# The first convolution of a two-layer kernel, from f32 products to three f16 products of halves

## What was changed

The pixels and the taps of the first convolution are split in two f16 halves, and each f32 product becomes three f16 products (high by high, low pixels by high taps, high pixels by low taps). ScalarE now scales the pixels by a table of each group (with the mean subtracted), and a second ScalarE instruction rounds a chunk to its high half; GpSimd subtracts that to get the low half. The f32 chunk has two buffers where it had four, so a load waits for the subtraction two chunks earlier. The bands hold the two halves of a tap beside each other, and GpSimd builds both in one f32 product. VectorE writes the two halves of the taps, and its evacuation multiplies by one factor and adds a level made once for each unit. The mean, scale and hidden tables of a group come from DRAM, where the statistics block stores them.

```diff
+        dve.wait_ge(consts_loaded, 16 * 12)
+        dve.tensor_reduce(most["up"][:], w2rot[:], AX.X, ALU.max)
+        link(dve.tensor_reduce(most["down"][:], w2rot[:], AX.X, ALU.min))
+        link(dve.tensor_scalar(most["down"][:], most["down"][:], -1.0, None, ALU.mult))
+        link(dve.tensor_tensor(most["up"][:], most["up"][:], most["down"][:], ALU.max))
...
-    xt = [sb(f"xt{k}", [H, XB, W]) for k in range(XCHUNKS)]
-    band0 = [sb(f"band0_{i}", [H, QB * K0, W0]) for i in range(2)]
+    xt = [sb(f"xt{i}", [H, XB, W]) for i in range(XT)]
+    x_hi = [sb(f"x_hi{k}", [H, XB, W], F16) for k in range(XCHUNKS)]
+    x_lo = [sb(f"x_lo{k}", [H, XB, W], F16) for k in range(XCHUNKS)]
+    band0 = [sb(f"band0_{i}", [H, QB * K0, W0, 2], F16) for i in range(2)]
     wmix = sb("wmix", [C, B * K0 * K0])
-    wrow = [sb(f"wrow{i}", [H, B * K0 * K0]) for i in range(2)]
+    wrow = [sb(f"wrow{i}", [H, B * K0 * K0, 2], F16) for i in range(2)]
+    HI, LO = 1, 0
+    table = [sb(f"table{i}", [H, TABLES, B]) for i in range(2)]
+    hidden = [sb(f"hidden{i}", [C, B]) for i in range(2)]
+    w2 = [sb(f"w2_{i}", [C, GC * K0 * K0]) for i in range(2)]
+    level = [sb(f"level{i}", [H, B]) for i in range(2)]
...
         def load(v, k):
-            need(sp, conv0_quad, QUADS * (v.u - 1) + XB // QB * (k + 1))
+            need(sp, x_low, XCHUNKS * v.u + k + 1 - XT)
             src = d["x_rows"][bass.ds(v.u, 1), :, XB * k:XB * (k + 1), :]
-            sp.dma_start(xt[k][:], src.rearrange("a h b w -> h (a b) w")).then_inc(x_loaded[k], 16)
+            sp.dma_start(xt[k % XT][:], src.rearrange("a h b w -> h (a b) w")).then_inc(x_loaded[k % XT], 16)
+
+        def load_tables(v):
+            need(sp, evac0_even, QUADS // 2 * GC * (v.group - 1))
+            need(sp, evac0_odd, QUADS // 2 * GC * (v.group - 1))
+            row = d["tables"][bass.ds(GC * v.group, 1), :]
+            sp.dma_start(table[v.gslot][:].rearrange("p i b -> p (i b)"),
+                         bass.AP(row.tensor, row.offset, [[0, H], [1, TABLES * B]],
+                                 runtime_checks=row.runtime_checks)).then_inc(table_in[v.gslot], 16)
+            sp.dma_start(w2[v.gslot][:], d["w2rot"][:, bass.ds(GC * K0 * K0 * v.group, GC * K0 * K0)]
+                         ).then_inc(hidden_in[v.gslot], 16)
+            sp.dma_start(hidden[v.gslot][:], d["hidden"][bass.ds(v.group, 1), :, :].rearrange("a c b -> (a c) b")
...
-            b = Unit(turn, j - 1)
+            b, w = Unit(turn, j - 1), Unit(turn, j + 5)
+            if o.real and o.c == 0:
+                load_tables(o)
             if n.real:
                 load_taps(n)
+            if w.real:
+                load(w, 3)
             if a.real:
                 halo_copies(a, 2)
                 halo_copies(a, 3)
@@ -511,15 +579,14 @@
                 store(b)
             if o.real:
                 load(o, 0)
-                load(o, 1)
             if n.real:
                 halo_copies(n, 0)
             if o.real:
-                load(o, 2)
+                load(o, 1)
             if n.real:
                 halo_copies(n, 1)
             if o.real:
-                load(o, 3)
+                load(o, 2)
...
-        def centre(v, k):
-            need(act, x_loaded[k], 16 * (v.u + 1))
-            for b in range(XB):
-                ins = nc.scalar.activation(xt[k][:, b, :], xt[k][:, b, :], ACT.Identity,
-                                           bias=t["negmean"][:, bass.ds(B * v.group + XB * k + b, 1)])
-            ins.then_inc(centred, 1)
+        def scale_x(v, k):
+            need(act, x_loaded[k % XT], 16 * (XCHUNKS // XT * v.u + k // XT + 1))
+            need(act, table_in[v.gslot], 16 * (v.turn + 1))
+            x = xt[k % XT]
+            for i in range(XB):
+                b = XB * k + i
+                ins = nc.scalar.activation(x[:, i, :], x[:, i, :], ACT.Identity, bias=table[v.gslot][:, 1, b:b + 1],
+                                           scale=table[v.gslot][:, 0, b:b + 1])
+            ins.then_inc(scaled, 1)
+
+        def high_x(v, k):
+            need(act, scaled, XCHUNKS * v.u + k + 1)
+            need(act, conv0_quad, QUADS * (v.u - 1) + XB // QB * (k + 1))
+            nc.scalar.activation(x_hi[k][:], xt[k % XT][:], ACT.Copy).then_inc(x_high, 1)
...
             if a.real:
                 pair(a, 4, a)
             if w.real:
-                centre(w, 2)
+                high_x(w, 1)
+                scale_x(w, 2)
             if a.real:
                 for k in (6, 7):
                     high(a, k)
+            if w.real:
+                high_x(w, 2)
             if n.real:
                 if j % GC == GC - 1:
                     root(n)
                 normalise(n, 0)
                 normalise(n, 1)
+            if w.real:
+                scale_x(w, 3)
+            if n.real:
                 pair(n, 0, n)
             if w.real:
-                centre(w, 3)
+                high_x(w, 3)
             if o.real:
-                centre(o, 0)
+                scale_x(o, 0)
             if n.real:
                 pair(n, 2, n)
             if o.real:
-                centre(o, 1)
+                high_x(o, 0)
+                scale_x(o, 1)
...
+        def low_x(v, k):
+            need(pool, x_high, XCHUNKS * v.u + k + 1)
+            nc.gpsimd.tensor_tensor(x_lo[k][:], xt[k % XT][:], x_hi[k][:], ALU.subtract).then_inc(x_low, 1)
 
         def band(v, q):
             need(pool, wrow_copied, v.u + 1)
             need(pool, conv0_quad, QUADS * v.u + q - 1)
             n = QB * K0
             shape = [H, n, P0, K0]
-            taps = wrow[v.slot][:, q * n * K0:(q + 1) * n * K0].rearrange("p (n j) -> p n j", j=K0)
-            nc.gpsimd.tensor_tensor(band0[q % 2][:].rearrange("p n (a j) -> p n a j", j=K0),
+            both = wrow[v.slot][:].rearrange("p n t -> p (n t)").bitcast(F32)
+            taps = both[:, q * n * K0:(q + 1) * n * K0].rearrange("p (n j) -> p n j", j=K0)
+            band = band0[q % 2][:].rearrange("p n h t -> p (n h t)").bitcast(F32)
+            nc.gpsimd.tensor_tensor(band.rearrange("p (n a j) -> p n a j", n=n, j=K0),
                                     t["mask0"][:].rearrange("p (a j) -> p a j", j=K0).unsqueeze(1).broadcast_to(shape),
                                     taps.unsqueeze(2).broadcast_to(shape), ALU.mult).then_inc(band0_built, 1)
...
                     band(w, q)
-                if q == 3 and o.real:
+                if q in (1, 3, 5) and w.real:
+                    low_x(w, q // 2 + 1)
+                if q == 5 and o.real:
                     mix(o)
+            if o.real:
+                low_x(o, 0)
 
...
-            dve.tensor_copy(wrow[v.slot][:], pw[:, 0:B * K0 * K0]).then_inc(wrow_copied, 1)
-
+            hi, lo = (wrow[v.slot][:, :, part] for part in (HI, LO))
+            dve.tensor_copy(hi, pw[:, 0:B * K0 * K0]).then_inc(wrow_high, 1)
+            need(dve, wrow_high, v.u + 1)
+            dve.tensor_tensor(lo, pw[:, 0:B * K0 * K0], hi, ALU.subtract).then_inc(wrow_copied, 1)
+
+        def set_level(v):
+            need(dve, table_in[v.gslot], 16 * (v.turn + 1))
+            need(dve, evac0_odd, QUADS // 2 * (v.u - 1))
+            dve.tensor_scalar(level[v.slot][:], table[v.gslot][:, 2, :], t["biasb"][:, bass.ds(v.u, 1)], None,
+                              ALU.add).then_inc(level_set, 1)
...
-            mean = t["negmean"][:, bass.ds(B * v.group + QB * q, QB)].unsqueeze(2).broadcast_to([H, QB, W])
-            dve.scalar_tensor_tensor(x1row[v.slot][:, QB * q:QB * (q + 1), :], p0[q % 2][:], t["biasb"][:, bass.ds(v.u, 1)],
-                                     mean, ALU.add, ALU.subtract).then_inc(evac0_done, 1)
+            rows = level[v.slot][:, QB * q:QB * (q + 1)].unsqueeze(2).broadcast_to([H, QB, W])
+            dve.scalar_tensor_tensor(x1row[v.slot][:, QB * q:QB * (q + 1), :], p0[q % 2][:], t["unscale"][:, 0:1],
+                                     rows, ALU.mult, ALU.add).then_inc((evac0_even, evac0_odd)[q % 2], 1)
...
                 if i == 5 and o.real:
                     copy_wrow(o)
+                if i == 6 and o.real:
+                    set_level(o)
...
-            need(pe, centred, XCHUNKS * v.u + q // 2 + 1)
+            need(pe, x_low, XCHUNKS * v.u + q // 2 + 1)
             need(pe, band0_built, QUADS * v.u + q + 1)
-            need(pe, evac0_done, QUADS * v.u + q - 1)
+            need(pe, (evac0_even, evac0_odd)[q % 2], QUADS // 2 * v.u + q // 2)
+            hi, lo = (x[QB * q // XB] for x in (x_hi, x_lo))
             for b in range(QB):
-                image = xt[QB * q // XB][:, (QB * q + b) % XB, :]
-                for k, dx in enumerate((1, 0, 2)):
-                    a, e = max(0, 1 - dx), W - max(0, dx - 1)
-                    ins = nc.tensor.matmul(p0[q % 2][:, b, a:e], band0[q % 2][:, b * K0 + dx, 0:H],
-                                           image[:, a + dx - 1:e + dx - 1], start=k == 0, stop=k == 2)
```

(95 more changed lines are left out.)

## The program it belongs to

```python
def reference(x, w1, gamma, beta, running_mean, running_var, w2, b2, bias, diff_metric):
    # x: (32, 96, 128, 128) f32; _gn: group norm in 32 groups of 3 channels
    # layer 0: a depthwise 3x3 convolution, its weights computed for each sample from the pooled pixels
    x = x + _L0_conv_ref(_gn(x), w1, gamma, beta, running_mean, running_var, w2, b2, bias)
    # layer 1: a depthwise 9x9 convolution, its weights a diffusion kernel of each channel
    x = x + _L1_conv_ref(_gn(x), diff_metric)
    return x

def _dynamic_weight(x, w1, gamma, beta, running_mean, running_var, w2, b2):
    h1 = jnp.mean(x, axis=(2, 3)) @ w1.T
    h1 = (h1 - running_mean) * jax.lax.rsqrt(running_var + BN_EPS) * gamma + beta
    return (jax.nn.sigmoid(h1) @ w2.T + b2).reshape(x.shape[0], DIM, K, K)
```

## Where the time went without the edit

| | before |
|---|---|
| median of 3 runs | 4560.57 us (4559.28 to 4564.36) |
| profiled execution: time, span | 4557.05 us, 4555.3 us |
| mean granted TensorE clock | 0.992 |
| busy share of the span: PE, DVE, ACT, POOL | 85%, 76%, 41%, 56% |
| from 1000 to 3000 us: PE, DVE, ACT, POOL busy | 1956.7, 1492.3, 945.2, 1279.2 us |
| DMA over the span | 68.4% of 16 engines, 182 GB/s |

### One profiled run, no edit

One profiled execution on the slowest core, in us unless ns is written; L12 is line 12 of the kernel. 1 busy time (PEld: TensorE's weight loads), 2 busy tenths in 40 slices (PEclk: granted clock), 3 DMA queues, 4 the chain that ended last, 5 costly groups with the idle time before them and its releaser, 6 DMA issues.

```text
span 4555.3 us, 119878 instructions
## 1 busy us (share of the span) xinstructions
PE 3886.2 (85%) x42978; PEld 3716.9 (82%) x42978; DVE 3443.2 (76%) x4865; ACT 1879.6 (41%) x4652; POOL 2539.8 (56%) x919
## 2 busy tenths in 40 slices
PE   0000489999999999999999999999999999999986
PEld 0000389999999999999999999999999999999985
DVE  8999677777777777777777777777777777777773
ACT  0000144544444454444444444444444444444432
POOL 1000386666666666666666666666666666666640
PEclk9999999999999999999999999999999999999998
DMA  9999336766666666666776666666766667666766
GB/s 398 428 428 428 139 90 143 167 159 162 152 162 157 159 154 162 161 160 152 165 165 157 161 154 166 158 158 151 165 158 158 153 164 165 157 162 152 163 144 155
DMA packets 667137, 830.25 MB, mean 182 GB/s; under 512 B 75600, under 2 KB 641584, under 8 KB 641872
## 3 DMA queue, kind: packets, MB, share of 16 engines
q1 hardware_dynamic: 666224, 820.69, 68.4%
q10 hardware_dynamic: 224, 0.70, 0.0%
HBM read 430.40 MB, written 202.03 MB: 139 GB/s over the span
## 4 chain that ended last, share of the span: by engine, by line
PE 72%; SPq 8%; DMA 3%; issue 3%; DVE 1%; ACT 1%; DVEq 0%; ACTq 0%
PE p L780 40%; PE p L822 24%; PE pt L790 6%; SPq L483 4%; DMA halo_top<-tile_lo 2%; DMA xt<-in_x_dram 2%; SPq L498 1%; PE pw L770 1%; SPq L475 1%; SPq L495 1%; ACT xt L535 0%; ACT tile_hi L558 0%; DVE tile_lo L711 0%; SPq L469 0%; DVE x1row L641 0%
## 5 line engine op out<-in xcount | busy, mean ns | idle before, releaser
L611 POOL TENSOR_TENSOR band<-mask,wrow 128x1548 f32<-128x1548 f32 x768 | 2461.1, 3206 | 1349.3 <-PE p L780 1330.0
L780 PE MATMUL p<-xt,band 128*128 128x127 f32 (+1 forms) x18432 | 2248.9, 279 | 15.4 <-ACT xt L535 8.3
L780 PEld LDWEIGHTS p<-xt,band 128*128 128x128 f32 x18432 | 2120.3, 192 | 23.1 <-ACT xt L535 11.9
L711 DVE TENSOR_TENSOR tile_lo<-pt,tile_hi 128x512 f16<-128x512 f32 x768 | 510.1, 687 | 804.1 <-ACT tile_hi L558 737.7
L822 PE MATMUL p<-taps_hi,tile_hi 128*128 128x192 f16 (+2 forms) x4224 | 1023.9, 247 | 84.8 <-DMA halo_top<-tile_lo 74.0
L535 ACT ACTIVATE xt<-xt,negmean 128x128 f32<-128x128 f32 x3072 | 937.2, 391 | 360.4 <-DMA xt<-in_x_dram 360.4
L558 ACT ACTIVATE tile_hi<-pt 128x512 f16<-128x512 f32 x768 | 444.4, 591 | 1431.3 <-PE pt L790 1430.9
L822 PE MATMUL p<-taps_lo,tile_hi 128*128 128x192 f16 (+2 forms) x4224 | 1020.4, 246 | 0.0
L822 PE MATMUL p<-taps_hi,tile_lo 128*128 128x192 f16 (+2 forms) x4224 | 982.4, 245 | 0.0
L650 DVE STREAM_TRANSPOSE strip<-x1row 128x1024 f32<-128x1024 f32 x384 | 877.2, 2284 | 0.0
L822 PE MATMUL p<-taps_bottom,halo_bottom 96*128 96x48 f16 (+2 forms) x4224 | 741.6, 186 | 0.0
(11 more groups left out here) (109 smaller groups left out, 1253.1 us busy)
## 6 DMA issues: line engine op xcount, KB each, us to landing
piece<-in_x_dram SPq DMA_DIRECT2D x96, 2048.0 KB, 22.1
xt<-in_x_dram SPq DMA_DIRECT2D x384, 512.0 KB, 5.2
out_dram<-strip SPq DMA_DIRECT2D x384, 512.0 KB, 7.3
halo_bottom<-tile_hi SPq DMA_DIRECT2D x768, 80.0 KB, 2.2
halo_top<-tile_hi SPq DMA_DIRECT2D x768, 80.0 KB, 2.1
halo_bottom<-tile_lo SPq DMA_DIRECT2D x384, 80.0 KB, 2.1
halo_top<-tile_lo SPq DMA_DIRECT2D x384, 80.0 KB, 2.1
taps_hi<-padded_taps SPq DMA_DIRECT2D x96, 124.0 KB
```

The lines of the kernel that those rows point to most:

```text
L611: nc.gpsimd.tensor_tensor(band0[q % 2][:].rearrange("p n (a j) -> p n a j", j=K0), t["mask0"][:].rearrange("p (a j) -> p a j", j=K0).unsqu ...
L711: dve.tensor_tensor(tile_lo[:, tiles_of(f), 0:H], pt[f % 2][:], tile_hi[:, tiles_of(f), 0:H], ALU.subtract).then_inc(lo_done, 1)
L780: ins = nc.tensor.matmul(p0[q % 2][:, b, a:e], band0[q % 2][:, b * K0 + dx, 0:H], image[:, a + dx - 1:e + dx - 1], start=k == 0, stop=k == 2)
```

## On the chip

The kernel now needs 11.6% more time.

The change made the kernel slower: 5088.66 us median (5081.81 to 5097.33, 4 runs) against 4560.34 us, a ratio of 1.1158 with a 95% interval of 1.1137 to 1.1178. The profiled execution has a span of 5082.7 us.

What follows compares the result with a forecast made beforehand. TensorE was taken to bound the kernel (35.1 us per channel), GpSimd as second limit (34.9); with 1.5 to 2 us of stalls about 36.9 us, 3.4 less over some 94 channels, 320 us: 4,240 us, range 4,100 to 4,430.

Steps and rivals of the forecast that it cites:

- TensorE's own gain: First convolution: a quad's 36 f16 products take 2.1 us in place of 2.78, 5.2 us less per channel.
- The strongest way to slower: Band halves read as gapped weights, load not hidden: 0.116 us per product, 11 us more per channel, some 5,600 us.
- GpSimd's added work: Four subtractions of about 2.1 us, 8.5 us per channel, on top of 26.4 us for bands and mix: 34.9 us.
- I allow 1.5 to 2 us of such stalls: TensorE and GpSimd waiting for each other with two buffers, and the DMA queue's fourth load: 1.5 to 2 us per channel.
- ScalarE and VectorE gain under 6 us of work per channel and keep room: Added work on these two engines: under 6 us per channel, with room kept.
- The load ahead of the halo copies: DMA queue: the fourth chunk's load stands before the halo copies and waits for a subtraction; within the 1.5 to 2 us stalls.

Runs made afterwards that it cites:

- two moves of instructions: Changed kernel with the mix issued behind the fourth band instead of the sixth and the fourth chunk's load put behind the halo copies: 4987.13 us, ratio 1.0936.

## Looking back

### Why the prediction was wrong

It forecast 4,240 us and a faster kernel; measured were 5089 us. The main cause of the outcome is idle time of TensorE at its hand-overs, the places where it waits for what another engine or the DMA queue makes in program order, while no engine was full (GpSimd was busy for 75% of the main loop): TensorE's idle time rose from 0.9 to 8.6 us per channel of 46.4, and with three hand-overs repaired (four f32 pixel buffers in place of two, the mix of the taps issued two bands and a subtraction earlier, VectorE's operations for the level and the scale no longer waiting for GpSimd) the kernel took 4639 us, 449 of the 528 us lost, with the same products, bands and subtractions.

- **TensorE's own gain: right.** Forecast were 2.1 us for a quad of 36 f16 products in place of 2.78; measured 2.01 at full clock. The strongest way to slower, band halves with a gap not hidden as weights at 0.116 us per product, didn't happen: 0.056 us, and a load took 98 ns where one without the gap takes 96.
- **GpSimd's added work: right in size.** Forecast 2.1 us for a subtraction, measured 2.138; bands unchanged at 3206 ns. With seven eighths of the subtraction left out on top of the three repairs the time fell by 142 us, in one run, and TensorE's wait for the group's variance by 108.5 us, since VectorE's operations ahead of it no longer waited for GpSimd.
- **"I allow 1.5 to 2 us of such stalls": the step that failed.** The stalls are 8.6 us of idle time per channel, not 2. Four waits make most of it in the whole run: halo copies 278.6 us (74.0 before), the mix 252.3 us (none before), the normalised rows 153.5 us (6.3 before), the group's mean 82.7 us (2.3 before). The mix was in the diff and was priced only as 0.7 us of work, not as an instruction that now stands behind two more bands and three subtractions on an engine in order, with TensorE waiting for it in every channel.
- **"ScalarE and VectorE gain under 6 us of work per channel and keep room": missed in what it left out.** From 1000 to 4200 us VectorE's busy time per channel rose from 30.6 to 34.9 us and ScalarE's from 19.5 to 26.3, a little more than forecast; whether that costs anything wasn't tried. Both kept room, but VectorE's operations with SBUF operands waited for GpSimd's instructions to end: 2485 ns for the level where 231 is possible, 2.9 and 2.4 us for two products of one element per partition. The level is new, and of the two products the first took 0.4 us before and the second 2.1; GpSimd is now busy for 3334.8 us where it was 2539.8. With only this taken away from the changed kernel it took 4999 us, 90 less, and on top of two moves of instructions 171 less. Even then two operations in the chain of the group's variance, 0.26 and 0.23 us before, took 1.8 and 2.2 us, and TensorE waited for them instead.
- **The load ahead of the halo copies: named as a source of stalls, but undoing it gave nothing back.** Moving it behind them made the changed kernel 27 us slower (5115 us), since the pixels then came late with two buffers. In the changed kernel the DMA queue itself waits 1147 us for tiles (267 before), so there the halo wait is at least in part that of late tiles. Once the three repairs are in, it goes with the queue: with eight of 24 copies of a unit left out, on top of the three repairs, it fell from 300.6 to 86.3 us and the kernel took 4402 us.
- **The clock: not in the sum.** The mean granted clock fell from 0.992 to 0.92, with 0.52 in the 3 us behind a wait of 2.33 us. TensorE's busy time per channel is 37.8 us (2609.4 us for 69.0 channels) and not the 35.1 forecast; the lower clock accounts for these 2.7 us by the estimate 37.8 times 0.92.

The gaps hide one another, so a sum of single effects misleads: the mix alone gave 112 us, VectorE's waits alone 90, the buffers alone 92, all three together 449. What stays open is the way from these 4402 us, which leave out a third of the halo copies, to the roughly 4,060 us that TensorE's work would allow by the forecast's sum (4560 less 96 times 5.2, an estimate). The largest wait left in the main loop is the one for the group's variance (140 us). Two operations of its chain on VectorE, the subtraction of the mean and the square, take 2.0 and 2.5 us there where 0.26 and 0.23 are possible, so the repair that helped in the chain of the scale suggests itself there; it wasn't tried.

### What to carry to other kernels

When a change shortens the work of the limiting engine by an eighth, every engine and queue that feeds it in order must be walked through at the new pace, instruction by instruction: for each hand-over, note the latest time at which it is needed and what stands ahead of it in its queue, the DMA queue's issue time included (0.6 us for each small copy). A chain that gets one more step needs more buffers rather than fewer (two more gave 92 us here). Before filling GpSimd, look on VectorE's critical chains for small operations with SBUF operands, since each may take as long as a GpSimd instruction (2 to 3 us here for 0.2 us of work); an operand in PSUM, or ScalarE, avoids it. Such a repair must take in all of them: with some left, the waiting moved there.

### What the runs showed of the hardware that was not expected

- A VectorE product of one element per partition with both operands in SBUF took up to the rest of the GpSimd instruction in progress, and 6544 ns at the mean in one kernel, about two GpSimd bands of 3208 ns; with one operand in PSUM it took 155 to 167 ns beside the same GpSimd work.
- The GpSimd bands weren't lengthened by this: 3206 ns at the mean in the kernel before and in the changed one, and 3208 and 3210 with the operands of those products in SBUF and in PSUM.
- In the kernel with the three repairs issuing took 31.9 of 38.84 us of a channel on one DMA queue at 0.66 of the DMA engines' time: a queue can be 82% full with the engines less so. The Trainium skill says that spreading DMAs over issuing engines brings no bandwidth and saves issue time only (DMA: Bandwidth & Descriptors, Rules for kernel authors); no run here spread them.
